# Layer norms written by other queues and in smaller pieces, and P2 of a group issued one group ahead, in a macaron block of FFN, attention and FFN

**Trace summary.** The page is one execution under the profiler, slowest core; times in us unless marked ns, Lnnn a source line. Parts: engine busy times, 40 slices in busy tenths (PEclk is TensorE's granted clock), DMA queues, the critical chain, the costliest instruction groups (busy, mean ns, idle before and its releaser), DMA issues.

```text
span 2321.5 us, 39116 instructions; the slowest of 8 cores (2302.2 to 2321.5 us)
## 1 busy us (share of the span) xinstructions
PE 2105.9 (91%) x13236; PEld 1280.0 (55%) x13236; DVE 1282.5 (55%) x2056; ACT 654.3 (28%) x1481; POOL 302.4 (13%) x128
## 2 busy tenths in 40 slices
PE   0569589999999999999999989999999999999979
PEld 0224256654757466654666537574657447574464
DVE  1684267455647456554574556464655456473543
ACT  4664133311413033211233114130324024130240
POOL 0595631001100011001010011000100011000100
PEclk9989799999999999999999999999999999999989
DMA  9768555555455536564355564555455644554142
GB/s 315 246 229 126 200 179 174 165 170 174 140 175 166 187 100 171 164 173 147 84 170 165 168 182 137 178 168 180 141 170 168 181 132 137 174 163 145 50 119 109
DMA packets 153933, 378.60 MB, mean 163 GB/s; under 512 B 13392, under 2 KB 63696, under 8 KB 133200
## 3 DMA queue, kind: packets, MB, share of 16 engines
q1 hardware_dynamic: 150624, 359.19, 50.8%
q0 software_dynamic: 2256, 14.68, 2.9%
q10 hardware_dynamic: 864, 2.24, 0.3%
HBM read 325.73 MB, written 58.72 MB: 166 GB/s over the span
## 4 chain that ended last, share of the span: by engine, by line
PE 66%; DVE 12%; DMA 9%; issue 7%; ACT 3%; SPq 1%; DVEq 1%; ACTq 0%
PE pA L756 22%; PE pA L680 11%; PE pY L756 9%; PE pY L680 6%; PE pA L787 4%; DVE hb L990 4%; PE pY L803 3%; PE pA L773 3%; ACT s L1257 3%; DVE xm L893 2%; DVE st L882 2%; PE pA L835 1%; DMA xa<-lnx 1%; DMA lnx<-ym 1%; DVE st L883 1%
## 5 line engine op out<-in xcount | busy, mean ns | idle before, releaser
L756 PE MATMUL pA<-big,hb 128*128 128x512 fp8e4 x2400 | 525.3, 379 | 0.0
L1257 ACT ACTIVATE s<-pA,b_sb 128x256 f32<-128x256 f32 x720 | 297.2, 472 | 608.9 <-PE pA L680 597.7
L756 PEld LDWEIGHTS pA<-big,hb 128*128 128x128 bf16 x2400 | 234.8, 98 | 276.8 <-issue 0.3
L990 DVE TENSOR_TENSOR hb<-pY,s 128x512 bf16<-128x512 f32 x240 | 165.9, 691 | 221.6 <-ACT s L1257 140.8
L680 PE MATMUL pA<-rg 128*128 128x256 f16 x1920 | 234.6, 273 | 36.3 <-ACT s L1257 36.3
L680 PEld LDWEIGHTS pA<-rg 128*128 128x128 fp8e4 x1920 | 184.1, 98 | 75.0 <-issue 50.6
L1366 POOL TENSOR_TENSOR big<-big,b2h 128x1024 f32<-128x1024 f32 x32 | 75.1, 2347 | 963.2 <-DVE xm L893 963.2
L1202 ACT ACTIVATE lnv<-mv,eps_t 128x1 f32<-128x1 f32 x96 | 28.2, 294 | 597.9 <-DVE mv L885 597.9
L680 PE MATMUL pA<-big,rg 128*128 128x256 f16 x1536 | 182.4, 274 | 15.6 <-DMA big<-lnx 15.6
L1366 POOL TENSOR_TENSOR x<-x,b2h 128x1024 f32<-128x1024 f32 x32 | 78.7, 2463 | 806.9 <-DVE xm L893 806.7
L680 PE MATMUL pA<-xa,rg 128*128 128x256 f16 x1344 | 163.3, 278 | 13.0 <-DMA xa<-lnx 6.7
(11 more groups left out here) (114 smaller groups left out, 2406.5 us busy)
## 6 DMA issues: line engine op xcount, KB each, us to landing
big<-w2s SPq DMA_DIRECT2D x105, 1024.0 KB, 5.5
rg<-w1q SPq DMA_DIRECT2D x240, 256.0 KB, 3.0
rg<-w1q SPq DMA_DIRECT2D x120, 384.0 KB, 3.6
lnx<-ym SPq DMA_DIRECT2D x64, 256.0 KB, 2.0
big<-w2t SPq DMA_DIRECT2D x16, 1024.0 KB, 13.7
big<-wv_d SPq DMA_DIRECT2D x14, 1024.0 KB, 6.1
big<-w1t SPq DMA_DIRECT2D x12, 1024.0 KB, 26.6
x<-x SPq DMA_DIRECT2D x16, 512.0 KB, 10.7
```

What stands on the lines that cost most here:

```text
L756: m = e.matmul(ps[b][:], lhs[:, fc, :], W2S_(n % 3, fc), start=(fc == 0 and name in OPENS), stop=(fc == 15), skip_group_check=True)
L990: e.tensor_tensor(h, ps[b][:].rearrange("p (s t) -> p s t", s=2), extra, ALU.add).then_inc(free[b], 1)
L1257: m = e.activation(dst[:, s], pA[b][:, s * 256:(s + 1) * 256], func, bias=b1_sb[:, fc:fc + 1])
```

**Timings so far.**

- median of three runs: 2322.91 us
- the profiled execution: 2323.23 us, span 2321.5 us
- spans of the eight cores: 2302.2 to 2321.5 us
- granted TensorE clock, mean of a core: 0.981 to 0.985
- busy: PE, DVE, ACT, POOL: 91%, 55%, 28%, 13%
- chain that ended last: PE, DVE, DMA, issue, ACT: 66%, 12%, 9%, 7%, 3%

**Task.**

```python
def _L0_attn_ref(x, w_q, w_k, w_v):          # B, T, D = 16, 2048, 1024
    q, k, v = x @ w_q, x @ w_k, x @ w_v      # einsum 'btk,kd->btd'
    scores = jnp.einsum('bqd,bkd->bqk', q, k) / jnp.sqrt(jnp.float32(D))
    scores = jnp.where(causal[None, :, :], scores, -jnp.inf)
    return jnp.einsum('bqt,btd->bqd', softmax(scores), v)

def _L0_ffn_ref(x, W1, b1, W2, b2):          # d_ff = 4096
    def _quantize(W):
        gamma = jnp.mean(jnp.abs(W))
        return jnp.clip(jnp.round(W / (gamma + EPS)), -1.0, 1.0)
    h = jax.nn.relu(jnp.einsum('bsd,fd->bsf', x, _quantize(W1)) + b1)
    return jnp.einsum('bsf,df->bsd', h, _quantize(W2)) + b2

x = x + 0.5 * _L0_ffn_ref(_layernorm(x), W1, b1, W2, b2)
x = x + _L0_attn_ref(_layernorm(x), w_q, w_k, w_v)
x = x + 0.5 * _L0_ffn_ref(_layernorm(x), W1, b1, W2, b2)
```

**Patch.**

1. The LN1 tiles of unit 0 are written and read back by GpSimd's DMA queue, with semaphores of their own. Unit 0's x is asked for after six tiles of W1, not eight, and the inverse deviations follow the W1 sums 6 to 9, not 8 to 11.
2. The last sixteen chunks of unit 0's second product go tile by tile, and LN2 of a tile follows as soon as its sum is done. The writes and the read back are issued by ScalarE. The first loads of the sums of W1 are issued ahead, behind the stores that they need.
3. In `SEQ`, P2 of group q+1 stands behind P1 of group q. W1's sums of a group come in four pieces, no longer three.
4. The norm of a tile within a pass goes in five pieces (two halves of the statistics, the inverse deviation, the scaling, the transpose) behind different blocks of the pass. The additions follow `BLOCKS`.

```diff
@@ -80,21 +80,30 @@
 A_USES, Y_USES = (4, 1, 4, 1), (2, 2)
 
 
-SEQ = [("P1", 0), ("P2", 0), ("P1", 1), ("P6", 0), ("P2", 1), ("P5", 0), ("P7", 0), ("P6", 1),
-       ("P4", 0), ("P3", 0), ("P5", 1), ("P7", 1)]
-for _q in range(2, FS):
-    SEQ += [("P1", _q), ("P2", _q), ("P4", _q - 1), ("P6", _q), ("P3", _q - 1), ("P5", _q), ("P7", _q)]
+SEQ = [("P1", 0), ("P2", 0), ("P2", 1), ("P6", 0), ("P5", 0), ("P7", 0)]
+for _q in range(1, FS):
+    SEQ += [("P1", _q)] + ([("P2", _q + 1)] if _q + 1 < FS else [])
+    SEQ += [("P4", _q - 1), ("P6", _q), ("P3", _q - 1), ("P5", _q), ("P7", _q)]
 SEQ += [("F", 0), ("P4", FS - 1), ("P3", FS - 1)]
 
 
-PIECES = (("P1", "P2"), ("P6", "P5", "P7"), ("P3", "P4"))
-PIECE_END = {"P2": 0, "P7": 1, "P3": 2}
-PIECE_AT = (0, 2, 5, 7)
+PIECES = (("P1",), ("P2",), ("P6", "P5", "P7"), ("P3", "P4"))
+PIECE_END = {"P1": 0, "P2": 1, "P7": 2, "P3": 3}
+PIECE_AT = (0, 1, 2, 5, 7)
 W1_AT = {"P1": 0, "P2": 1, "P6": 2, "P5": 3, "P7": 4, "P3": 5, "P4": 6}
 
 
-H_DONE = [(n, q) for n, q in SEQ if n in ("P2", "P7", "P3")]
-H_HALF = 1 + max(k for k, (n, q) in enumerate(H_DONE) if q < FS // 2)
+BLOCKS = [({"P1": "C11", "P7": "C22", "P3": "C12"}[n], q) for n, q in SEQ if n in ("P1", "P7", "P3")]
+H_HALF = 1 + max(k for k, (n, q) in enumerate(BLOCKS) if q < FS // 2)
+
+
+LN_AT = {}
+for _i in range(4):
+    _k = BLOCKS.index(("C11", 2 * _i))
+    LN_AT[_k] = ("first", _i)
+    LN_AT[_k + 1 if _i else _k] = ("second", _i) if _i else ("both", _i)
+    LN_AT[_k + 3] = ("norm", _i)
+    LN_AT[_k + 4] = ("turn", _i)
 PASSES = 2 * NU - 1
 
 
...
@@ -413,6 +424,44 @@
         return [k for k in ORDER if k[0] != "AT"].index((kind, c)) - 1
 
 
+    def wait_written(e, n):
+
+        if n > UT:
+            e.wait_ge(dWr, 16 * (n - UT))
+        else:
+            e.wait_ge(dWr0, 16 * n)
+
+    def wait_turned(e, which, c):
+
+        u = LN[which, c] // 4
+        if u > 0:
+            e.wait_ge(dT[u % 2], 64 * ((u + 1) // 2))
+        else:
+            e.wait_ge(dT0, 64)
+
+    def ln_write_on(e, which, c, i):
+
+        n = LN[which, c] + i
+        src, dst = (ym, lnk) if which == "LN2" else (ym_h, lnx)
+        e.wait_ge(v_tr, n + 1)
+        e.dma_start(out=dst[n // 4, (n % 4) * 4:(n % 4 + 1) * 4].rearrange("a j q e -> (a j) (q e)"),
+                    in_=src[:, :]).then_inc(dWr if n >= UT else dWr0, 16)
+
+    def ln_read_on(e, which, c):
+
+        n = LN[which, c]
+        if which == "LN2":
+            src = lnk[n // 4]
+            dst = xa_bf
+        else:
+            src = lnx[n // 4]
+            dst = XT[which == "LN3"]
+        wait_written(e, n + UT)
+        for q in range(4):
+            e.dma_start(out=dst[32 * q:32 * q + 32, 0:4096].rearrange("j (a e) -> j a e", a=16),
+                        in_=src[:, :, q, :].rearrange("a j e -> j a e")
+                        ).then_inc(dT[n // 4 % 2] if n >= UT else dT0, 16)
+
     def sync_prog(e):
         A, Y = Ring(4), Ring(2)
 
@@ -422,38 +471,21 @@
 
         def ln_write(which, c, i):
 
-            n = LN[which, c] + i
-            src, dst = (ym, lnk) if which == "LN2" else (ym_h, lnx)
-            e.wait_ge(v_tr, n + 1)
-            e.dma_start(out=dst[n // 4, (n % 4) * 4:(n % 4 + 1) * 4].rearrange("a j q e -> (a j) (q e)"),
-                        in_=src[:, :]).then_inc(dWr, 16)
+            ln_write_on(e, which, c, i)
 
         def ln_read(which, c):
 
-            n = LN[which, c]
-            if which == "LN2":
-                src = lnk[n // 4]
-                dst = xa_bf
-            else:
-                src = lnx[n // 4]
-                dst = XT[which == "LN3"]
-            e.wait_ge(dWr, 16 * (n + UT))
-            for q in range(4):
-                e.dma_start(out=dst[32 * q:32 * q + 32, 0:4096].rearrange("j (a e) -> j a e", a=16),
-                            in_=src[:, :, q, :].rearrange("a j e -> j a e")).then_inc(dT[n // 4 % 2], 16)
+            ln_read_on(e, which, c)
 
         def load_w2(k, s):
             e.dma_start(out=slot(s), in_=w2t[k]).then_inc(dF[s], 16)
 
         def start():
             for j in range(16):
-                if j == 8:
+                if j == 6:
                     for i in range(UT):
                         load_x(0, i)
                 e.dma_start(out=w_slot(0, j), in_=w1t[j]).then_inc(w_sem(0, j)[0], 16)
-            for i in range(UT):
-                ln_write("LN1", 0, i)
-            ln_read("LN1", 0)
             for k in range(4):
                 load_w2(k, SLOT[k])
             k = 4
@@ -478,9 +510,12 @@
                 for piece in range(2):
                     e.dma_start(out=w2s[PRODUCTS.index(at), :, piece * 4096:(piece + 1) * 4096],
                                 in_=W2B_(j, k, piece)).then_inc(dB, 16)
-            for i in range(UT):
-                ln_write("LN2", 0, i)
-            ln_read("LN2", 0)
+            for i in range(2):
+                e.wait_ge(dTS[i], 16 * FS // 2)
+            for i in range(3):
+                e.wait_ge(dS1[i], 32 * len([f for f in range(FS) if f % 3 == i]))
+            for g in range(4):
+                load_w1(0, g)
 
         def load_entry(n):
 
@@ -506,16 +541,9 @@
 
         def first_loads():
 
-            for i in range(2):
-                e.wait_ge(dTS[i], 16 * FS // 2)
-            for i in range(3):
-                e.wait_ge(dS1[i], 32 * len([f for f in range(FS) if f % 3 == i]))
-            for g in range(3):
-                load_w1(0, g)
-
             e.wait_ge(dB, 96)
             e.wait_ge(dTB, 64)
-            for g in range(3):
+            for g in range(4):
                 load_w1(1, g)
             for n in range(3):
                 load_entry(n)
...
@@ -715,18 +742,20 @@
                     for dh in range(2):
                         b, u = open_bank(ring, free)
                         banks.append((ps[b], full[b]))
-                for fc in range(FC):
-                    if fc % 2 == 0:
+                order = [(fc, i) for fc in range(FC // 2) for i in range(UT)]
+                order += [(fc, i) for i in range(UT) for fc in range(FC // 2, FC)]
+                for fc, i in order:
+                    if fc % 2 == 0 and i == 0:
                         e.wait_ge(s_q, 16 + fc // 2 + 1)
-                    h_ready(fc)
-                    for i in range(UT):
-                        for dh in range(2):
-                            ps, full = banks[2 * i + dh]
-                            m = e.matmul(ps[:], h_(fc, i * 128, (i + 1) * 128),
-                                         W2_(fc, dh),
-                                         start=(fc == 0), stop=(fc == FC - 1))
-                            if fc == FC - 1:
-                                m.then_inc(full, 1)
+                    if i == 0:
+                        h_ready(fc)
+                    for dh in range(2):
+                        ps, full = banks[2 * i + dh]
+                        m = e.matmul(ps[:], h_(fc, i * 128, (i + 1) * 128),
+                                     W2_(fc, dh),
+                                     start=(fc == 0), stop=(fc == FC - 1))
+                        if fc == FC - 1:
+                            m.then_inc(full, 1)
                 return
             for q in range(7):
                 for pair in range(2):
...
@@ -880,29 +909,43 @@
             if n >= 2:
                 e.wait_ge(v_st, n - 1)
             e.bn_stats(st[:, n % 2, 0:6], xt[:, 0:512])
-            e.bn_stats(st[:, n % 2, 6:12], xt[:, 512:1024]).then_inc(v_bn, 1)
+
+        def stats_second(which, c, i):
+            n = LN[which, c] + i
+            e.bn_stats(st[:, n % 2, 6:12], X_(c, i)[:, 512:1024]).then_inc(v_bn, 1)
             e.wait_ge(v_bn, n + 1)
             e.bn_aggr(mv[:, n % 4, :], st[:, n % 2, :]).then_inc(v_st, 1)
 
+        def stats(which, c, i):
+            stats_first(which, c, i)
+            stats_second(which, c, i)
+
         def norm(which, c, i):
+            scaled(which, c, i)
+            turn(which, c, i)
+
+        def scaled(which, c, i):
             n = LN[which, c] + i
-            flat, turned = (xm, ym) if which == "LN2" else (xm_h, ym_h)
+            flat = xm if which == "LN2" else xm_h
             e.wait_ge(s_rs, n + 1)
             if n > 0:
                 e.wait_ge(v_tr, n)
             e.tensor_scalar(flat[:, :], X_(c, i), mv[:, n % 4, 0:1], rstd[:, n % 4:n % 4 + 1],
                             ALU.subtract, ALU.mult).then_inc(v_xm, 1)
+
+        def turn(which, c, i):
+            n = LN[which, c] + i
+            flat, turned = (xm, ym) if which == "LN2" else (xm_h, ym_h)
             e.wait_ge(v_xm, n + 1)
             if n > 0:
-                e.wait_ge(dWr, 16 * n)
+                wait_written(e, n)
             e.transpose(turned[:, :].rearrange("p (q b i) -> p q b i", q=4, b=DC),
                         flat[:, :].rearrange("p (b q j) -> p q b j", b=DC, q=4)).then_inc(v_tr, 1)
 
         def operand_sums(kind, c):
 
             n = 4 * pass_of(kind, c)
```

(57 more changed lines are left out.)

**Predicted.** Outside three stretches TensorE was taken as the bound, its work unchanged. Gains of 15 (first norms), 23 (LN2 of unit 0) and 15 us (later passes) summed to 53 us, so 2270 us, range 2246 to 2298.

**Outcome.** The edit hardly moved the run time (-0.45%).

The changed kernel is faster, by far less than forecast. Its time is 2317.48 us (median of 20 runs), beside 2329.85 us for the kernel before, measured again in 20 runs. A few runs of either lie far above the others; the ratio leaves those out and is 0.9955, 95% interval 0.9941 to 0.9969. That is about 10 us gained (0.0045 times 2330) where 53 were forecast.

What follows compares the result with a forecast made beforehand.

Steps and rivals of the forecast that it cites:

- first norms: Start of kernel, LN1 of unit 0: on GpSimd's queue with x asked for earlier, the stage starts and ends about 15 us earlier.
- LN2 of unit 0: Before the later passes: the query products' 17.34 us wait goes; next stage starts at about 304 us, not 327: 23 us.
- fifteen later passes: TensorE's 59 waits for ScalarE copies, 38.7 us, mostly go; about 1 us comes back per pass; net 15 us.
- I expect a write to take some 4 us: First norms: a normalised tile's write on GpSimd's queue takes some 4 us; before, the first landed after 17.08 us.
- three of four norms finish under the matmuls, so this wait goes: LN2 of unit 0: with three of four norms done under the matmuls, the query products' 17.34 us wait disappears.
- GpSimd's sums as the limit there: Stage after LN2 also needs GpSimd's stored sums, last issued at 297.7 us; not shortened, so gain is 23 us at most.
- The pieces were sized too low: Later passes: five smaller norm pieces and the earlier P2 together take most of the 38.7 us of copy waits.
- The cost of the last group without a P2: Each later pass: one 0.87 us product stands where two copies of 0.85 us must pass; about 1 us comes back.
- the earlier P2 among what helps: Later passes: P2 a group ahead, with the five norm pieces, should take most of the 38.7 us of waits.
- VectorE as the danger: Hooked passes: nearly full VectorE delays each of 120 groups 0.6 us, costing 72 us, giving about 2335 us; slower chance 0.06.

**Why the prediction was wrong.**

The forecast was 53 us: 15 from the first norms and 23 from LN2 of unit 0, both ahead of the fifteen later passes, and 15 inside them. The 38 us ahead of the passes are what failed: the passes began 12.4 us later than before (338.4 against 326.0 us), while they themselves became 19.6 us shorter. By parts: the norm work in five pieces is worth about 36 us by itself, but moving P2 a group ahead costs about 20 of them and writing LN1 under the weight loads about 8 more, while the LN2 part brings next to nothing. With the norm work in pieces, the old order of products and the old start, the kernel took 2290.88 us (0.9843 of before; W1's sums came in four pieces there too, but TensorE waited no less for them: 5.4 us, 3.8 before); with P2 ahead added 2315.34 us (0.9934); with all of the change 2317.48 us (0.9955).

**First norms: 15 us gained were forecast; the first matmul came 13.0 us later (95.3 against 82.3 us).** The failed step is "I expect a write to take some 4 us" on GpSimd's queue, a figure that no row stood behind. I had taken the 17.08 us of the first write as time in SyncE's queue. About half of it was, going by the 8 to 9 us of the same write on the other queues; the rest is the DMA engines, which were 93% busy from 30 to 94 us after the change. Under the loads each of the four writes took 8 to 9 us, and they go one after another, for there is one buffer. Before, the first waited behind W1 (its last load landed 0.7 us ahead of it), and the other three took 2 us each because W2 itself stood behind the norm. The change let W2 flow and so took that quiet stretch away. With W2 held back, the last two writes fell to 4.32 and 2.32 us on the same queue; with the writes on ScalarE's queue and W2 flowing, three took 9 us. The Trainium skill has this in "DMA: Bandwidth & Descriptors", section "Issuing engines are not separate DMA queues": DMAs of the three engines run on the same 16 DMA engines and interleave, whichever engine started them. The traces here agree: 8 to 9 us on GpSimd's queue, 9 on ScalarE's. On top, the read back by GpSimd took 14.3 us, of which 9.21 were a stop ahead of its fourth DMA. With the change but for LN1, written as before, the kernel took 2309.61 us (0.9921).

**LN2 of unit 0: 23 us were forecast; what came can't be told from nothing (3 us by the ratios, none ahead of the passes).** The step that failed is "three of four norms finish under the matmuls, so this wait goes". One did. The first write was issued at 219 us and landed at 246, under GpSimd's copies of Wq, Wk and Wv and SyncE's stores, and the matmuls of the second layer ended at 231. The second tile's transpose waits for that write, and the writes of the other tiles behind it. From the start of the last of these matmuls to the first query product it was 58.4 us before and 57.2 after (means). Two things filled the place of the wait: ScalarE, which now issues these writes in order with its copies, held up the product of Wq and Wk 25.23 us instead of 10.1; and VectorE ran beside GpSimd's sums, with the scaling of a tile 2.2 to 6.15 us (before, three of four took 0.81 and one 3.06) and the four key copies 8.81 us instead of 1.43. That second effect is in the Trainium skill, "SBUF — State Buffer", section "Who interferes with whom": VectorE's copy and tensor_scalar can need the port pair that it shares with GpSimd, and whoever comes second stands still. The traces fit it, but no run took it apart. With LN1 as before and 5 MB of the traffic (unit 1's x and stores of W2's parts) held back, the query product came 11 us earlier, and 5 us of that were left at the first later pass. I had named GpSimd's sums as the limit there. The chain of waits before the change doesn't go through them: the last one, issued at 297.7 us, had landed at 301.9, and what the pass waited for was the last LN1 tile of unit 1, its read back, and W1's sums that SyncE asked for behind it:

```profile
316.05 2.37 DMA lnx<-ym
...
320.71 6.14 DMA rg<-w1q
```

**The fifteen later passes: 15 us net were forecast, and with the earlier P2 and the norm in pieces alone the kernel gained 15 (0.9934).** The match is luck: two errors cancel. The pieces were sized too low: they gave 34 us inside the passes (763.0 to 728.9), and the waits for ScalarE's copies fell from 38.7 to 9.9 us. The cost of the last group without a P2 was forecast at 1 us a pass and came out near it: in a pass seen closely it was 0.76 (48.28 against 47.52), and over the fourteen passes behind the first 9.1. What I missed is the first pass, 8.7 us longer with P2 ahead (60.1 against 51.4): P2 of group 2 needs weights that were asked for too late, and waited 6.86 us for them. And I counted the earlier P2 among what helps; the runs show nothing that it gains.

**VectorE as the danger.** The case for slower, that a nearly full VectorE would delay every group, did not come: the passes that carry norm work, without the first, took 48.3 to 51.2 us where they had taken 50.0 to 53.4. VectorE wasn't nearly full either: before, it was busy 33.2 us in 50 and 36.6 in 51 of two such passes. (The 2335 us given for that case don't follow from its own terms: 2270 and 72 are 2342.)

**What to carry to other kernels.**

When a small transfer waits in a queue behind large ones, ask what it would take with those large ones running beside it; here 17 us became 8 to 9, not 2, on either other queue. A transfer that lets others start when it moves out of the way loses its own quiet time to them, so price the whole chain of small transfers under the new traffic. And when a change has several parts that meet in one loop, run each alone: one part here was worth three times the whole.

**What the runs showed of the hardware that I had not expected.**

- A 256 KB write took 2.0 to 2.4 us with quiet DMA engines and 8 to 9 us (7 to 10 over all cores) beside one stream of 1 MB loads on another queue. Under GpSimd's weight copies it took 17 to 31 us over the cores of three runs; there, in the changed kernel, the DMA engines were as busy (99%, 200 to 222 us) as under the loads (99%, 40 to 79 us) but moved 173 GB/s in place of 324. Other stores shared that stretch, so the part of the copies alone is open.
- Four reads back of 256 KB each, issued by GpSimd, stopped ahead of the fourth: 9.21 us under load, 4.4 us with little else moving. On all eight cores of both runs the fourth went out 0.33 to 0.34 us after the third had landed; why was not tested. On SyncE and ScalarE all four went out within 2 us.
